# Loading W through GpSimd's queue and rearranging the start of a 1354-node graph kernel

## The chip, the cores and the metric

The kernel runs on one core of a Trainium2 chip. A core has five engines that run side by side, each through its own list of instructions: TensorE (PE in the profile), VectorE (DVE), ScalarE (ACT), GpSimd (POOL) and SyncE (SP), which mostly starts DMA transfers. The engines meet only at semaphores. The metric is the device time of one execution in microseconds (us). Before the change it is 216.85 us, the median of 3 runs (216.73 to 216.93).

## The reference

The adjacency matrix A is 1354 x 1354, x has 64 features per node. Cut to what matters:

```python
def _laplacian(A):
    d = jnp.sum(A, axis=-1)
    dinv = 1.0 / jnp.sqrt(d)
    return A * dinv[:, None] * dinv[None, :]

S = _laplacian(A)
P = seg = eye(N)
for i in range(2):                 # theta has two entries
    seg = seg @ S
    P = P + seg * sigmoid(theta)[i]
S = _laplacian(P)
S = where(rank in the row < 4, S, 0)     # the four largest of each row
out = layernorm(x + (S @ x) @ W.T + b)
```

The heavy part is the square of the scaled adjacency, one 1354 x 1354 x 1354 product. The projection of x by W is small; the kernel does it first, and gathers four rows of the projected x per node at the end.

## The kernel before, in words

The nodes are cut into 11 tiles of 128 rows (the last has 74). A tile t of A is summed by rows, and divided by the sums it becomes R. R is held as two fp16 parts: RH, the high part, and RL, what is left. The product of R with itself uses the three terms high x high, high x low and low x high, so `product(place, i, m, k, n)` is one term n of row tile i and inner tile k: three matmuls over 512, 512 and 330 columns of `acc` in PSUM. The stationary side of a product is a transposed block of R, held in RT. Tiles 0 and 1 are transposed by TensorE into the PSUM tile `tp` and copied from there to RT by ScalarE or VectorE; later tiles are transposed by DMA. FILLS lists the four groups of 8 blocks that TensorE transposes: 0 and 1 are the first and the second blocks of tile 0, 2 and 3 those of tile 1. The first half of `tp` takes groups 0 and 2, the second half groups 1 and 3 and, for a moment, block 0 of tile 0.

All order is written by hand: each engine's list is fixed, and semaphores hold it back. At the start this matters, because tiles of A are still arriving.

- SyncE issues the left half of tile 0 (L233), the transposed x (`xt_sb`, L234), the two halves of tile 1 and then the other tiles. ScalarE's own queue brings the right half of tile 0 (L395) and, behind it, W (`wt_sb`, L396).
- GpSimd makes the identity matrix (L316, L318), clears the padding of RL (L320) and then copies some columns of each tile from RH to RL (L326 to L328), which the DMA transposes need.
- VectorE runs `left_hi(t)`: the sum of the right half (L548), the sum and its reciprocal (L552, L554), and the left half of RH (L556, semaphore `hi_left`). Then comes RL (L535 in two halves for tile 0, L528 for the others, semaphore `lo_ready`). Between the two for tile 1 stands `fill(1)` (L541), the copy of tile 0's second blocks. Then come the copy of the projections (L566) and `fill(3)`, and after it tile 2: reciprocal (L517), RH (L522), RL (L528).
- ScalarE runs the sum of the left half (L375), the right half of RH (L380, `hi_right`), the copy of one block (L393), the copies `copy_first` (L386) of groups 0 and 2, and the row sums of later tiles (L362).
- TensorE first runs 48 matmuls on the identity whose result is not used (L783), then waits for `hi_left` of tile 0 and goes through transposes (L801, L803), products (L815) and projections (L828). Six projections, each two passes because the data are fp32, must be done before their copy L566, and that copy before anything is written to the second place of `acc`.

After tiles 0 and 1 TensorE handles inner tiles 2, 3, 4, 5, 6, 10, 7, 8, 9 in this order for row tiles 0 and 1, six terms per inner tile, then row tile after row tile. VectorE and ScalarE finish the rows of each, and VectorE finishes the last tile after TensorE's last product.

Of the kernel before, what the change touches and what calls it, by code (L numbers as in the profile page):

```python
# [6 lines left out]
def build_poly_top4_gnn(nc, x, x_t, adj, theta, w_t, b, out):  # L7
# [14 lines left out]
    ACT = mybir.ActivationFunctionType  # L22

    N, C = x.shape
    P = 128
# [36 lines left out]
    EPS = 1e-5  # L62
    WARM_UP = 12
    HY = T // 2 + 1
    Y_CUTS = (5, 6)
    SPLIT = 64
# [4 lines left out]
    with ctx:  # L71
# [76 lines left out]
        adj_landed = [sem(f"adj_landed{t}") for t in range(T)]  # L148
        small_landed = sem("small_landed")
        theta_landed = sem("theta_landed")  # L150
        b_landed = sem("b_landed")
# [20 lines left out]
        block_ready = sem("block_ready")  # L172
        block_copied = sem("block_copied")
        tp_copied = sem("tp_copied")
        rt_landed = [sem(f"rt_landed{t}") for t in range(NT, T)]
# [139 lines left out]
        def _(pool):  # L315
            nc.gpsimd.memset(ident[:, :], 0.0).then_inc(ident0, 1)  # L316
            pool.wait_ge(ident0, 1)
            nc.gpsimd.affine_select(out=ident[:, :], in_=ident[:, :], compare_op=ALU.not_equal, fill=1.0,  # L318
                                    base=0, pattern=[[-1, P]], channel_multiplier=1).then_inc(ident_ready, 1)
            nc.gpsimd.memset(RL[:, :, N:NL], 0.0).then_inc(cleared, 1)  # L320
            pool.wait_ge(cleared, 1)
# [36 lines left out]
        def _(act):  # L358
# [24 lines left out]
            def copy_first(t):  # L383
                act.wait_ge(tp_ready, 2 * t + 1)
                b = 1 if t == 0 else 0
                nc.scalar.activation(RT[:, b:8, t * P:(t + 1) * P],  # L386
                                     tp[:, 0, b * P:8 * P].rearrange("p (b c) -> p b c", c=P),
                                     ACT.Copy).then_inc(first_fill, 1)

            def copy_block():  # L390

                act.wait_ge(block_ready, 1)
                nc.scalar.activation(RT[:, 0, 0:P], tp[:, 1, 0:P], ACT.Copy).then_inc(block_copied, 1)  # L393

            act.dma_start(A[:, 0, HALF:N], adj[0:P, HALF:N]).then_inc(adj_landed[0], 16)  # L395
            act.dma_start(wt_sb, w_t[:, :]).then_inc(small_landed, 16)  # L396
            act.wait_ge(cols_set, 1)
# [4 lines left out]
            left_sum(1)  # L402
            copy_first(0)
            right_hi(1)
            row_sum(2)
            copy_first(1)
            for n in range(3, T):
# [87 lines left out]
        def _(dve):  # L495
# [66 lines left out]
            left_hi(1)  # L562
            fill(1)
            lo_part(1)
            dve.wait_ge(y_ready, HY)
# [213 lines left out]
        def _(pe):  # L779
# [9 lines left out]
            def transpose_blocks(f):  # L789

                t, b0, b1 = FILLS[f]
                if f in (2, 4):
                    pe.wait_ge(first_fill, f // 2)
                elif f in (3, 5):
                    pe.wait_ge(tp_copied, f // 2)
                for j in range(b0, b1):
# [28 lines left out]
            def project(pairs):  # L825

                for j in pairs:
                    nc.tensor.matmul(y_acc[:, j * 2 * C:(j + 1) * 2 * C], xt_sb[:, j * P:(j + 1) * P], wt_sb,  # L828
                                     start=True, stop=True).then_inc(y_ready, 1)

            pe.wait_ge(hi_left, 1)
            transpose_blocks(0)
            pe.wait_ge(block_copied, 1)
            product(0, 0, P, 0, 0)
            pe.wait_ge(small_landed, 32)
            project(range(Y_CUTS[0]))
            pe.wait_ge(lo_ready, at[0])
            product(0, 0, P, 0, 1)
            transpose_blocks(1)
            project(range(Y_CUTS[0], Y_CUTS[1]))  # L840
            pe.wait_ge(hi_left, 2)
            transpose_blocks(2)
            pe.wait_ge(first_fill, 1)
            product(0, 0, P, 1, 0)
            pe.wait_ge(tp_copied, 1)
            product(0, 0, P, 0, 2)
            product(0, 0, P, 1, 2)
# [5 lines left out]
            for k in range(2):  # L853
                product(1, 1, P, k, 0)
                product(1, 1, P, k, 1)
            pe.wait_ge(tp_copied, 2)
            for k in range(2):
# [170 lines left out]
```

## Time and profile before

| what | value |
|---|---|
| median of 3 runs | 216.85 us (216.73 to 216.93) |
| the profiled execution | 217.0 us, of which the span of the trace is 215.1 us |
| PE busy | 209.8 us, 98% of the span |
| DVE / ACT / POOL busy | 163.7 / 51.4 / 81.4 us |
| DMA | 19.56 MB, most of it in the first fifth of the span |

The span starts with the first instruction that the profiler has and ends with the last; 1.9 us of the execution's time lies around it. A row of the timeline merges neighbouring instructions of one kind, so that its duration runs from the start of the first to the end of the last. Ends of matmuls are modelled, so a stream of them is best read by its starts.

### The profile page before, as it was taken

The page shows a single profiled execution, that of the slowest core. Times are in us where ns is not written, and L with a number is a line of the kernel's source. Part 1 is how long each engine was busy: PE and PEld are TensorE (multiplying, and loading weights), DVE is VectorE, ACT ScalarE, POOL GpSimd, SP SyncE. Part 2 cuts the span into 40 slices and gives each one's busy share as a digit, 9 for nine tenths or more (in the row PEclk, how much of TensorE's full clock was granted, in tenths as well). Part 3 has the DMA queues.
Part 4 walks back from the last instruction along what each step waited for, and adds up shares of the span by engine and source line. Part 5 has one row for each costly group of instructions (what it writes and reads, how often), then busy time and mean ns, then how long its engine had stood idle before and what let it go on. Part 6 is the DMA issues. An engine that isn't in the chain of part 4 may idle for free.

```text
span 215.1 us, 3739 instructions
## 1 busy us (share of the span) xinstructions
PE 209.8 (98%) x1411; PEld 118.4 (55%) x1411; DVE 163.7 (76%) x289; ACT 51.4 (24%) x69; POOL 81.4 (38%) x108
## 2 busy tenths in 40 slices
PE   7999999999999999999999999999999999999993
PEld 6855555545555555555555555555558755545892
DVE  1997986099914999369999999999239239689995
ACT  4698979040002000002020020020020262100001
POOL 4447996000014000006666484664600602524270
PEclk9999999999999999999999999999999999999999
DMA  6999996999919700330010010100100100000010
GB/s 218 400 400 310 214 230 131 157 195 197 205 44 243 134 0 0 113 83 11 13 24 18 12 26 20 18 18 12 31 3 3 34 10 0 18 12 21 17 23 18
DMA packets 35882, 19.56 MB, mean 91 GB/s; under 512 B 32740, under 2 KB 32968, under 8 KB 35868
## 3 DMA queue, kind: packets, MB, share of 16 engines
q1 hardware_dynamic: 32670, 17.10, 33.3%
q0 software_dynamic: 1408, 1.44, 3.4%
q10 hardware_dynamic: 1790, 0.83, 1.4%
q8 instruction: 8, 0.13, 0.3%
q14 instruction: 6, 0.05, 0.1%
HBM read 11.79 MB, written 0.71 MB: 58 GB/s over the span
## 4 chain that ended last, share of the span: by engine, by line
PE 93%; DVE 4%; issue 1%; POOL 0%; ACT 0%; POOLq 0%; DVEq 0%
PE acc L815 83%; PE acc L898 4%; PE acc L783 2%; PE acc L892 2%; PE tp L803 1%; PE acc L828 1%; PE acc L907 1%; DVE row_b L671 1%; DVE row_b L768 1%; DVE prod L747 0%; DVE prod L749 0%; DVE prod L757 0%; DVE row_b L687 0%; DVE prod L754 0%; PE acc L905 0%
## 5 line engine op out<-in xcount | busy, mean ns | idle before, releaser
L815 PE MATMUL acc<-RH,RT 128*128 128x512 f16 (+3 forms) x672 | 143.3, 342 | 0.0
L815 PEld LDWEIGHTS acc<-RH,RT 128*128 (+1 forms) x672 | 64.4, 97 | 57.2 <-issue 0.8
L815 PE MATMUL acc<-RL,RT 128*128 128x512 f16 (+5 forms) x352 | 86.7, 341 | 0.0
L353 POOL DMA_INDIRECT row_b<-y_scratch,idx x44 | 50.3, 1144 | 83.7 <-DVE idx L658 69.3
L815 PEld LDWEIGHTS acc<-RL,RT 128*128 (+3 forms) x352 | 34.1, 97 | 29.7
L435 ACT ACTIVATE prod<-acc,t1s 128x1354 f32<-128x1354 f32 x8 | 11.1, 1386 | 56.9 <-PE acc L815 36.8
L635 DVE SCALAR_TENSOR_TENSOR prod<-A,c,prod 128x1354 f32<-128x1354 f32 (+1 forms) x9 | 14.5, 1609 | 13.4 <-ACT prod L435 7.3
L595 DVE SCALAR_TENSOR_TENSOR row_a<-A,row_b 128x1354 bf16<-128x1354 f32 (+1 forms) x11 | 16.5, 1563 | 7.2 <-DMA row_b<-col_scratch 7.2
L651 DVE TENSOR_TENSOR prod<-prod,row_a 128x1354 f32<-128x1354 f32 (+4 forms) x13 | 17.2, 1322 | 5.5 <-DMA row_a<-col_scratch 5.1
L595 DVE SCALAR_TENSOR_TENSOR row_b<-A,row_a 128x1354 bf16<-128x1354 f32 (+1 forms) x11 | 16.5, 1567 | 6.1 <-DMA row_a<-col_scratch 6.1
L528 DVE SCALAR_TENSOR_TENSOR RL<-A,rdS,RH 128x1354 f16<-128x1354 f32 (+1 forms) x10 | 16.7, 1667 | 3.3 <-ACT RH L370 3.3
L454 ACT ACTIVATE std<-mv,eps 128x1 f32<-128x1 f32 (+1 forms) x11 | 3.2, 292 | 61.7 <-DVE mv L681 60.1
L706 DVE MAX8 top<-prod 128x8 f32<-128x1354 f32 (+1 forms) x10 | 15.7, 1572 | 0.3
L658 DVE FIND_INDEX8 idx<-top,prod 128x8 uint32<-128x1354 f32 (+1 forms) x10 | 15.6, 1562 | 0.0
L327 POOL COPY RL<-RH 128x74 f16<-128x74 f16 (+1 forms) x11 | 12.8, 1160 | 0.0
L671 DVE SCALAR_TENSOR_TENSOR row_b<-row_b,wgt 128x64 f32<-128x64 f32 (+1 forms) x40 | 11.3, 283 | 1.1
L362 ACT ACTIVATE RH<-A 128x1354 f16<-128x1354 f32 (+1 forms) x9 | 11.8, 1317 | 0.0
L892 PE MATMUL acc<-RH,RT 128*32 128x512 f16 (+1 forms) x84 | 10.1, 355 | 0.0
L898 PE MATMUL acc<-RH,RT 128*32 128x450 f16 x42 | 10.0, 353 | 0.0
L335 POOL COPY RT<-RT 128x16 f16<-128x16 f16 x20 | 2.8, 198 | 15.7 <-SPq L276 15.7
L328 POOL COPY RL<-RH 128x20 f16<-128x20 f16 (+1 forms) x11 | 8.2, 747 | 0.0
L907 PE MATMUL acc<-RL,RT 128*16 128x512 f16 (+3 forms) x33 | 8.1, 353 | 0.0
(126 smaller groups left out, 150.6 us busy)
## 6 DMA issues: line engine op xcount, KB each, us to landing
A<-adj_dram SPq DMA_DIRECT2D x8, 677.0 KB, 11.7
row_a<-col_scratch SPq DMA_DIRECT2D x2, 677.0 KB, 5.1
row_b<-y_scratch,idx POOLq DMA_INDIRECT x44, 2.5
row_b<-col_scratch SPq DMA_DIRECT2D x1, 677.0 KB, 4.7
A<-adj_dram SPq DMA_DIRECT2D x2, 320.0 KB, 4.7
prod<-xt_dram SPq DMA_DIRECT2D x1, 384.0 KB, 4.5
A<-adj_dram ACTq DMA_DIRECT2D x1, 357.0 KB, 4.1
A<-adj_dram SPq DMA_DIRECT2D x1, 357.0 KB, 5.8
```

What stands on the lines that cost most here:

```text
L327: nc.gpsimd.tensor_copy(RL[0:m, t, N + K1:N + P], RH[0:m, t, c:N])
L353: pool.indirect_dma_start(z[0:P, q % 2, k, :], None, y_dram[:, :], bass.IndirectOffsetOnAxis(ap=idx[0:P, q % 2, k:k + 1], axis=0)).then_in ...
L528: nc.vector.scalar_tensor_tensor(out=RL[0:m, t, 0:N], in0=A[0:m, t, :], scalar=rdS[0:m, t:t + 1], in1=RH[0:m, t, :], op0=ALU.mult, op1=ALU ...
L595: nc.vector.scalar_tensor_tensor(out=halves[0:m, h, :], in0=A[0:m, t, :], scalar=1.0, in1=row[0:m, :], op0=ALU.mult, op1=ALU.mult, accum_o ...
L635: then(nc.vector.scalar_tensor_tensor(out=prod[0:m, s, :], in0=A[0:m, i, :], scalar=c0[0:m, i:i + 1], in1=prod[0:m, s, :], op0=ALU.mult, o ...
L651: then(nc.vector.tensor_tensor(place, place, row_a[0:m, a:z_], ALU.mult))
L658: nc.vector.max_index(idx[0:m, q % 2, :], top[0:m, :], prod[0:m, s, :]).then_inc(picked, 1)
L671: ins = nc.vector.scalar_tensor_tensor(out=o[0:m, s, :], in0=z[0:m, s, k, :], scalar=wgt[0:m, s, k:k + 1], in1=src, op0=ALU.mult, op1=ALU.add)
L706: then(nc.vector.max(top[0:m, :], prod[0:m, q % SLOTS, :]))
L815: last = nc.tensor.matmul(acc[0:m, place, to:to + z_ - a], RT[0:rows_k, block_k, bass.ds(i * P, m)], moving[0:rows_k, k, a:z_], start=k == ...
L892: nc.tensor.matmul(acc[r * STRIP:(r + 1) * STRIP, 0, a:z_], RT[0:rows_k, block_k, at_row:at_row + STRIP], moving[0:rows_k, k, a:z_], start ...
L898: return nc.tensor.matmul(acc[3 * STRIP:4 * STRIP, 0, r * BANK:r * BANK + SIDE], RT[0:rows_k, block_k, at_row:at_row + STRIP], moving[0:ro ...
```

## The change

W is issued from GpSimd's queue, after the identity matrix and ahead of the memset of RL, and has a semaphore of its own. The loop of unused matmuls is 9 times 4 long in place of 12 times 4. After it TensorE waits for W and for the transposed x, does two of the six projections (AHEAD) and one more unused matmul (GAP), and only then waits for `hi_left` of tile 0. The transposes of tile 0's second blocks stand ahead of its high x low product. These blocks are copied by ScalarE (`copy_rest`, a new function) and not by VectorE (`fill(1)`), and the product that uses them, term 2 of tile 0, moves ahead of tile 1's transposes. ScalarE does `copy_first(1)` ahead of the row sum of tile 2. VectorE makes tile 1's RL in two halves.

```diff
-    WARM_UP = 12
+    WARM_UP = 9
-    Y_CUTS = (5, 6)
+    Y_CUTS = (4, 6)
+    AHEAD = 2
+    GAP = 1
...
+            pool.dma_start(wt_sb, w_t[:, :]).then_inc(w_landed, 16)
             nc.gpsimd.memset(RL[:, :, N:NL], 0.0).then_inc(cleared, 1)
...
+            def copy_rest():
+
+                t, b0, b1 = FILLS[1]
+                act.wait_ge(tp_ready, 2)
+                nc.scalar.activation(RT[:, b0:b1, t * P:(t + 1) * P], tp[:, 1, :].rearrange("p (b c) -> p b c", c=P),
+                                     ACT.Copy).then_inc(rest_copied, 1)
...
-            act.dma_start(wt_sb, w_t[:, :]).then_inc(small_landed, 16)
...
             copy_first(0)
+            copy_rest()
             right_hi(1)
+            copy_first(1)
             row_sum(2)
-            copy_first(1)
...
             left_hi(1)
-            fill(1)
-            lo_part(1)
+            lo_half(1, 0, HALF, hi_left)
+            lo_half(1, HALF, N, hi_right).then_inc(lo_ready, 1)
...
-                if f in (2, 4):
-                    pe.wait_ge(first_fill, f // 2)
-                elif f in (3, 5):
-                    pe.wait_ge(tp_copied, f // 2)
+                if f == 2:
+                    pe.wait_ge(first_fill, 1)
+                elif f == 3:
+                    pe.wait_ge(rest_copied, 1)
...
+            pe.wait_ge(w_landed, 16)
+            pe.wait_ge(small_landed, 16)
+            project(range(AHEAD))
+            for _ in range(GAP):
+                idle_matmul()
             pe.wait_ge(hi_left, 1)
             transpose_blocks(0)
             pe.wait_ge(block_copied, 1)
             product(0, 0, P, 0, 0)
-            pe.wait_ge(small_landed, 32)
-            project(range(Y_CUTS[0]))
+            project(range(AHEAD, Y_CUTS[0]))
             pe.wait_ge(lo_ready, at[0])
+            transpose_blocks(1)
             product(0, 0, P, 0, 1)
-            transpose_blocks(1)
             project(range(Y_CUTS[0], Y_CUTS[1]))
+            pe.wait_ge(rest_copied, 1)
+            product(0, 0, P, 0, 2)
             pe.wait_ge(hi_left, 2)
             transpose_blocks(2)
             pe.wait_ge(first_fill, 1)
             product(0, 0, P, 1, 0)
-            pe.wait_ge(tp_copied, 1)
-            product(0, 0, P, 0, 2)
             product(0, 0, P, 1, 2)
             pe.wait_ge(lo_ready, at[1])
             transpose_blocks(3)
...
-            pe.wait_ge(tp_copied, 2)
+            pe.wait_ge(tp_copied, 1)
```

TensorE's list before, behind the first product of tile 0 (L803 are transposes, L815 products, L828 projections; `acc<-RL,RT` is the high x low term):

```order
L828 MATMUL acc<-prod 128x128 [waits small_landed]
L828 MATMUL acc<-prod 128x128 x4
L815 MATMUL acc<-RL,RT 128x512 [waits lo_ready]
L815 MATMUL acc<-RL,RT 128x512
L815 MATMUL acc<-RL,RT 128x330
L803 MATMUL tp<-ident,RH 128x128 x2
L803 MATMUL tp<-ident,RL 128x128 x6
L828 MATMUL acc<-prod 128x128
L803 MATMUL tp<-ident,RH 128x128 [waits first_fill,hi_left]
```

And in the changed kernel, whose lines are some 12 further down (L815 are now transposes, L827 products, L840 projections):

```order
L840 MATMUL acc<-prod 128x128 x2
L815 MATMUL tp<-ident,RH 128x128 [waits lo_ready]
L815 MATMUL tp<-ident,RH 128x128
L815 MATMUL tp<-ident,RL 128x128 x6
L827 MATMUL acc<-RL,RT 128x512 x2
L827 MATMUL acc<-RL,RT 128x330
L840 MATMUL acc<-prod 128x128 x2
L827 MATMUL acc<-RH,RT 128x512 [waits rest_copied]
L827 MATMUL acc<-RH,RT 128x512
L827 MATMUL acc<-RH,RT 128x330
L815 MATMUL tp<-ident,RH 128x128 [waits first_fill,hi_left]
```

Two projections have gone from this stretch, the transposes have moved ahead of the high x low product, and a product that waits for ScalarE's copy now stands ahead of tile 1's transposes.

ScalarE's list before, from the sum of tile 1's left half on:

```order
L375 ACTIVATE RH,dS<-A 128x640 [waits left_landed1]
L386 ACTIVATE RT<-tp 128x7x128 [waits tp_ready]
L380 ACTIVATE RH<-A,rdS 128x714 [waits rd_ready]
L362 ACTIVATE RH,dS<-A 128x1354 [waits adj_landed2]
L386 ACTIVATE RT<-tp 128x8x128 [waits tp_ready]
L362 ACTIVATE RH,dS<-A 128x1354 [waits adj_landed3]
```

And in the changed kernel (L399 is `copy_rest`, L391 `copy_first`, L385 `right_hi`, L367 the row sum):

```order
L380 ACTIVATE RH,dS<-A 128x640 [waits left_landed1]
L391 ACTIVATE RT<-tp 128x7x128 [waits tp_ready]
L399 ACTIVATE RT<-tp 128x8x128 [waits tp_ready]
L385 ACTIVATE RH<-A,rdS 128x714 [waits rd_ready]
L391 ACTIVATE RT<-tp 128x8x128 [waits tp_ready]
L367 ACTIVATE RH,dS<-A 128x1354 [waits adj_landed2]
L367 ACTIVATE RH,dS<-A 128x1354 [waits adj_landed3]
```

A copy of eight blocks has come in ahead of `right_hi(1)`, and the row sum of tile 2 now stands behind both copies.

## Rows read from the trace of the kernel before

**Rows 1.** The page: the span, and busy time of the engines.
```profile
span 215.1 us, 3739 instructions
PE 209.8 (98%) x1411; PEld 118.4 (55%) x1411; DVE 163.7 (76%) x289; ACT 51.4 (24%) x69; POOL 81.4 (38%) x108
```

**Rows 2.** The chain that ended last, in order: start us, us, what.
```profile
1.58 5.32 PE acc L783 x48
...
8.31 1.11 PE acc L828 x10
9.42 0.57 PE acc L815 x3
9.99 0.45 PE tp L803 x8
...
13.46 144.30 PE acc L815 x753
```

**Rows 3.** Timeline, first 7 us: start, us, engine, line, what, idle before.
```profile
1.17 0.28 POOL L318 TENSOR_SCALAR_AFFINE_SELECT ident<-ident 128x128 f16<-128x128 f16 x1 [0.25 <-POOL ident L316]
1.41 1.76 POOL L320 MEMSET RL<- 128x2002 f16 x1
4.95 0.90 DVE L548 SCALAR_TENSOR_TENSOR RH<-A 128x714 f16<-128x714 f32 x1 [3.85 <-DMA A<-adj_dram]
6.29 0.56 DVE L556 TENSOR_SCALAR RH<-A,rdS 128x640 f16<-128x640 f32 x1
6.88 1.76 DVE L535 SCALAR_TENSOR_TENSOR RL<-A,rdS,RH 128x640 f16<-128x640 f32 x2
```

**Rows 4.** DMA issues: line's target and source, count, KB, us to landing.
```profile
prod<-xt_dram SPq DMA_DIRECT2D x1, 384.0 KB, 4.5
prod<-wt_dram ACTq DMA_DIRECT2D x1, 64.0 KB, 5.0
```

**Rows 5.** GpSimd's own transfers, the gathers of L353: ns of one, then landing.
```profile
L353 POOL DMA_INDIRECT row_b<-y_scratch,idx x44: 938/962/1691, 98.1 to 208.6; - x44
DMA to landing us min/median/max: 2.3/2.5/3.9
```

**Rows 6.** Stretches: us, PE, PEld, DVE, ACT, POOL busy, PEclk, DMA, GB/s.
```profile
3.60:5.60 2.00, 2.00 (x21) 2.00 (x20) 0.65 (x1) 0.83 (x2) 0.00 (x0) 1.00 1.02 376
```

**Rows 7.** Timeline from tile 0's first copy to the second hi part.
```profile
7.23 0.28 ACT L393 ACTIVATE RT<-tp 128x128 f16<-128x128 f16 x1
7.56 0.75 PE L815 MATMUL acc<-RH,RT 128*128 128x512 f16 x3
8.12 0.91 ACT L386 ACTIVATE RT<-tp 128x896 f16<-128x896 f16 x1
9.93 0.89 ACT L380 ACTIVATE RH<-A,rdS 128x714 f16<-128x714 f32 x1 [0.90 <-DVE rdS L554]
```

**Rows 8.** Timeline from VectorE's fill to the second place of acc.
```profile
10.48 0.69 DVE L541 COPY RT<-tp 128x1024 f16<-128x1024 f16 x1
10.73 1.31 ACT L362 ACTIVATE RH<-A 128x1354 f16<-128x1354 f32 x1
11.09 1.70 DVE L528 SCALAR_TENSOR_TENSOR RL<-A,rdS,RH 128x1354 f16<-128x1354 f32 x1
12.04 1.00 ACT L386 ACTIVATE RT<-tp 128x1024 f16<-128x1024 f16 x1
12.71 0.94 DVE L566 COPY prod<-acc 128x768 f32<-128x768 f32 x1
13.87 0.73 PE L815 MATMUL acc<-RH,RT 128*128 128x512 f16 x3
14.35 0.93 DVE L522 TENSOR_SCALAR RH<-A,rdS 128x1354 f16<-128x1354 f32 x1
15.32 1.68 DVE L528 SCALAR_TENSOR_TENSOR RL<-A,rdS,RH 128x1354 f16<-128x1354 f32 x1
17.10 1.42 ACT L370 ACTIVATE RH<-A,rdS 128x1354 f16<-128x1354 f32 x1 [1.43 <-DVE rdS L517]
```

More of the change, by code:

```diff
@@ L149, in build_poly_top4_gnn @@
         small_landed = sem("small_landed")
+        w_landed = sem("w_landed")
         theta_landed = sem("theta_landed")
@@ L173, in build_poly_top4_gnn @@
         block_copied = sem("block_copied")
+        rest_copied = sem("rest_copied")
         tp_copied = sem("tp_copied")
```

## The prediction

> **What bounds the kernel now.** I read the page first: PE is busy for 209.8 of the 215.1 us of the span [rows 1]. Then the chain of work that ended last: from 1.58 us on it lies on PE, and from 13.46 us it is one unbroken piece of 753 matmuls, 144.30 us long [rows 2]. So whatever brings that piece forward brings the end forward by as much, and nothing done for VectorE, ScalarE or the queues counts unless PE waits for it. The change touches only the start, so the question is when PE begins its first work in the second place of acc, the row at 13.87 us [rows 8]; there, with tile 1 done, all dense work begins.
>
> Next, how full PE is from the first transposes (6.90 us, the end of the warm-up piece [rows 2]) to 13.87, which is 6.97 us. Prices per piece from the chain: eight transposes 0.45, three matmuls of a product 0.57, ten projection passes 1.11, so 0.22 for one projection of two passes [rows 2]. The work is four groups of transposes (1.80), six products (3.42) and six projections (1.33), together 6.55. Only 0.42 us is waiting or slow running. The whole change can therefore give at most what it takes out of the stretch (two projections, 0.44) plus that 0.42, or 0.86.
>
> **Two projections ahead of tile 0.** The warm-up is 48 matmuls in 5.32 us, 0.11 each [rows 2]. 128 columns in that time is the 1.2 GHz level, although the granted clock in the row of that stretch reads 1.00 [rows 6]; the transposes behind it take 0.45 / 8 = 0.056, the 2.4 GHz level. 36 matmuls end at about 1.58 + 36 x 0.107 = 5.4. Then PE waits for x and W. x lands at 1.17 + 4.5 = 5.7 (its issue stands just behind the one of tile 0's left half; 4.5 from [rows 4]). W is not in the trace as a direct transfer from GpSimd. Its bounds: issued at 1.45, behind the identity [rows 3], plus the shortest landing of GpSimd's gathers 2.3 gives 3.8; plus the 5.0 that W took on ScalarE's queue [rows 4] gives 6.5. I take the long gather, 3.9 [rows 5], so 5.4: the first gather of a run is among the slow ones, and the DMA engines are full (share 1.02 [rows 6]). Then x decides, at 5.7. Four passes at half pace cost 4 x 0.22 = 0.89 and the extra matmul 0.11, so PE is ready again at 6.7, ahead of the transposes at 6.90. Cover: 0.2 us; a W later than 5.9 delays everything one for one. Had W stayed where it was (1.19 + 5.0 = 6.2) the cover would be gone. Gain in the stretch: 0.44.
>
> **W on another queue.** GpSimd's issue takes about 0.96 (the median [rows 5]), so the memset of 1.76 us [rows 3] ends at 4.3 and not at 3.2; GpSimd's next work comes past 7 us, so this costs nothing. The packets of W do cost: before, they followed the right half of tile 0 on one queue; now they may pass it. 64 KB at the 376 GB/s of that stretch [rows 6] is 0.17 us, by which VectorE's first sum (4.95 [rows 3]) can start later, and the whole chain behind it. Bounds 0 and 0.17, from a W that comes wholly behind the half and one wholly ahead; I take 0.1.
> The Trainium skill, DMA: Bandwidth & Descriptors, section "SWDGE vs HWDGE vs iDMA", says that an SDMA engine goes round between its queues, and that GpSimd's queue is a different one from those of SyncE and ScalarE. By that rule W's packets mix with tile 0's and the term would be nearer 0.17; no row of before shows this pair of queues at once.
>
> **The rearranged middle**, worked through in time, without that 0.1. Tile 0's first product starts at 7.56, as before, since it waits for a copy that hangs on VectorE and ScalarE (7.23 + 0.28 [rows 7]). It ends at 8.14, two projections take it to 8.58, and the second transposes wait for RL of tile 0: 6.88 + 1.76 = 8.64 [rows 3], so 8.70 with the hop. They are issued until 9.15, and the last one's result is there at about 9.32. PE goes on with the high x low product (to 9.72) and two projections (to 10.16). ScalarE is free from 9.03 (8.12 + 0.91 [rows 7]), so `copy_rest` runs from 9.35 for 1.00, as the other copy of 8 blocks does [rows 8], to 10.35. PE waits for it: 10.16 to 10.40. **That is the new wait, 0.24 us**, and it eats half of the gain. The product goes to 10.97. `right_hi(1)` was at 9.93 [rows 7] and is now queued behind the copy: 10.27 + 0.89 = 11.16, which reaches PE at 11.2; the sixth transpose of tile 1 would be issued at 11.25, so it just doesn't wait. Transposes to 11.42, two products to 12.56.
>
> VectorE meanwhile loses the fill of 0.69 us (10.48 [rows 8]). Its left half of tile 1's RL runs from 10.50 and the right half, which needs 11.16, from 11.35, together 1.76 as for tile 0, so tile 1's RL is there at 12.3 in place of 12.79 (11.09 + 1.70). PE comes at 12.56 and doesn't wait. Transposes to 13.01, the last product of the stretch to **13.58**. The copy of the projections starts at 12.25 and takes 0.94, to 13.2, so it no longer delays the second place. 13.87 - 13.58 = 0.29; less 0.1 for W's packets gives 0.19.
>
> **Does the gain survive tile 2?** PE gets there six products later, at 17.0, before at 13.87 + 6 x 0.574 = 17.3. RL of tile 2 was ready at 15.32 + 1.68 = 17.00 [rows 8]. ScalarE's order now is copy_first(1) (waits for tile 1's transposes, 11.6 to 12.6) and then the row sum of tile 2, which was at 10.73 [rows 8] and is now at about 12.5 to 13.95 with its read-out. VectorE's fill of tile 1 ends at 13.9 and its reciprocal thus starts at 14.0 where it started at 14.17. So of VectorE's 0.69 only 0.17 is left here: RL of tile 2 at 16.83, seen by PE at 16.9. Slack 0.15, no stall. Tile 3 hangs on L370 at 17.10, which moves with it; PE needs it 3.4 us later with over 0.3 us to spare. ScalarE's later start of its next row sums is absorbed by its idle 1.43 us before L370 [rows 8].
>
> **Sum.** 216.85 - 0.44 + 0.24 - 0.09 (the remainder of the old waits) + 0.1 = 216.66; I say 216.7. The profiled execution was 217.0, 1.9 more than its span, and would become 216.8; it is 0.15 above the median of the runs.
>
> **The rivals.** The measurement of this kernel tells 0.2%, 0.43 us, from no change.
> - *Forecast and its neighbours*: gain 0 to 0.43, or a small loss where copy, W's packets and tile 2's slack all come out badly (0.24 grows to 0.5 if `copy_rest` starts late). Chance 0.76, all of it within 0.2%.
> - *The clock is not raised in time, slower.* Before, PE is busy without a gap from 1.58 to 6.90; now there is a gap at 5.4, passes at the low level, and one more gap at 6.7. If PE stays at 1.2 GHz past 7.2 us, its work goes at half pace. The price is half of the extra low stretch. Its longest would be a second one as long as the first, 5.6 us, so 2.8 us; a middle value is 1.4, so 218.1. It decides from 1.25 us of extra low stretch on (0.62 lost against 0.19 gained). For it: the gap is real. Against it: both gaps together are some 0.5 us. Chance 0.09.
> The Trainium skill, TensorE: Matmul & The Clock Gate, section "What's actually happening", says that throttled is the default state and that recent activity of the PE releases it. That rule speaks against thinning out the warm-up; if it held here with no tolerance the sum would be this rival's 218.1.
> - *W is late, slower.* At W = 6.5 PE is free at 7.5 in place of 6.9: 0.6 lost, 0.29 gained, 217.2, still within 0.2%. It decides only from W at 6.65 on, beyond the bound, if GpSimd's first transfer takes longer than all 44 gathers. Chance 0.05.
> - *The waits vanish, faster.* `copy_rest` costs PE nothing and the old waits go: 0.44 + most of 0.42, so 216.85 - 0.65 = 216.2. Against it, the copy is 1.00 us and PE has 0.84 us of other work for it after the transposes' result. Chance 0.10.
> - *The move of W does nothing*: x holds PE until 5.7 anyway; true, but W must not come after it, so this doesn't change the time.
>
> **Numbers.** 216.7; range 216.2 to 217.3, from the case of no waits up to W at its bound with a little of the clock. Faster by over 0.2% 0.10, within 0.76, slower 0.14.
>
> **What the profile would show.** Warm-up x36 and four passes of the projection before 6.9. First transposes at 6.9 to 7.1. A wait of PE for ScalarE's copy of about 0.24 at 10.2. Tile 1's RL ready at 12.3 to 12.5. The second place of acc starts at 13.6 to 13.8 in place of 13.87. PE dense from there. It is wrong if transposes or projections after 7.3 take 0.11 and 0.22 apiece and pass (clock), if W's semaphore comes after 5.9, or if PE waits at tile 2, near 17 us.

## The result and the profile after

The changed kernel takes 218.24 us (median of 14 executions, 216.84 to 218.55) against 216.83 before (14 executions, 216.66 to 217.02). The ratio is 1.0045, interval 1.0032 to 1.0058: slower, by little, but clear of no change. It is taken from all the executions and not from the two medians, which alone would give 1.0065; so do the ratios below. The median hides two groups. Six executions lie at 216.84 to 217.33 and eight at 218.22 to 218.55, with nothing between them. The profiled one, 218.35 with a span of 216.4, is of the upper group.

The chain that ended last in the changed kernel answers to [rows 2] (start us, us, what):

```profile
1.69 5.11 DMA prod<-wt_dram
6.85 1.22 PE acc L840 x4
8.28 0.75 PE tp L815 x7
9.03 1.01 PE acc L827 x3
10.04 0.44 PE acc L840 x4
...
10.96 1.03 ACT RT L399
...
14.84 144.30 PE acc L827 x753
```

The dense piece is the same 144.30 us long, but starts at 14.84 where it started at 13.46. At its head stand two links that the chain before did not have: the transfer of W, and ScalarE's copy. The timeline of the same stretch answers to [rows 3], [rows 7] and [rows 8] (L795 unused matmuls, L840 projections, L815 transposes, L827 products, L399 the new copy):

```profile
1.59 4.04 PE L795 MATMUL acc<-ident 128*128 128x128 f16 x36 [1.59 <-POOL ident L322]
1.69 0.73 POOL L324 DMA_DIRECT2D prod<-wt_dram  x1 [0.23 <-issue]
4.94 0.90 DVE L560 SCALAR_TENSOR_TENSOR RH<-A 128x714 f16<-128x714 f32 x1 [3.83 <-DMA A<-adj_dram]
6.28 0.55 DVE L568 TENSOR_SCALAR RH<-A,rdS 128x640 f16<-128x640 f32 x1
6.85 1.22 PE L840 MATMUL acc<-prod 128*128 128x128 f32 x4 [1.22 <-DMA prod<-wt_dram]
8.07 0.95 PE L815 MATMUL tp<-ident,RH 128*128 128x128 f16 x7
8.82 1.22 PE L827 MATMUL acc<-RH,RT 128*128 128x512 f16 x3
9.87 0.61 PE L840 MATMUL acc<-prod 128*128 128x128 f32 x4
10.96 1.02 ACT L399 ACTIVATE RT<-tp 128x1024 f16<-128x1024 f16 x1 [0.85 <-PE tp L815]
12.04 0.33 PEld L827 LDWEIGHTS acc<-RH,RT 128*128 128x128 f16 x3 [0.29 <-ACT RT L399]
12.80 0.96 DVE L547 SCALAR_TENSOR_TENSOR RL<-A,rdS,RH 128x714 f16<-128x714 f32 x1 [1.40 <-ACT RH L385]
15.24 0.73 PE L827 MATMUL acc<-RH,RT 128*128 128x512 f16 x3
```

Read it from the top. VectorE's data for tile 0 are there at 6.83, as before. TensorE ended its unused matmuls at 5.4 (by their starts; the modelled end is 5.6) and sat idle until W came at 6.80; only then did it do the two projections, so that the transposes began a good microsecond late. And everything until about 9.8 runs at the lower level: four projection passes take 1.22 us there and 0.61 at 9.87, a product 1.22 where the one of before took 0.75 [rows 7]. Before, the change of level came between 6.9 and 7.5 us. The granted clock is no help here: it reads 1.00 all through, as in [rows 6]. The level is read off the pace: the transposes at 8.07 start 0.107 us apart, as they do in a profile further down where the granted clock reads 0.50.

A second profile of the very same kernel, taken later, fell in the lower group (217.01 us). The same rows there:

```profile
6.86 0.71 PE L840 MATMUL acc<-prod 128*128 128x128 f32 x4 [1.46 <-DMA prod<-wt_dram]
...
7.52 0.55 PE L815 MATMUL tp<-ident,RH 128*128 128x128 f16 x7
8.05 0.75 PE L827 MATMUL acc<-RH,RT 128*128 128x512 f16 x3
8.63 0.61 PE L840 MATMUL acc<-prod 128*128 128x128 f32 x4
...
10.80 0.33 PEld L827 LDWEIGHTS acc<-RH,RT 128*128 128x128 f16 x3 [0.29 <-ACT RT L399]
...
14.00 0.73 PE L827 MATMUL acc<-RH,RT 128*128 128x512 f16 x3
```

W is as late, the wait for the copy is the same 0.29, but TensorE is at the 2.4 GHz level. The second place of acc starts at 14.00 and not at 15.24. These 1.24 us are nearly all of the 1.34 between the two executions. So there are two losses: a small one also in the lower group (14.00 in place of the 13.58 to 13.68 of the prediction, and of 13.87 before; the group lies about 217.0, where before is 216.83), and one of 1.2 to 1.5 us in more than half of them.

### The profile page after: what moved, and what is told of

It is laid out like the page before. It is cut to its first block, busy times and chain, and to the rows that moved or that the text cites. A ratio compares the mean times of both kernels' runs of the same rounds, so it can differ in the third digit from the quotient of the medians.

```text
span 216.4 us, 3712 instructions
## 1 busy us (share of the span) xinstructions
PE 209.8 (97%) x1400; PEld 118.2 (55%) x1400; DVE 163.4 (76%) x289; ACT 52.4 (24%) x70; POOL 82.6 (38%) x109
## 4 chain that ended last, share of the span: by engine, by line
PE 90%; DVE 4%; DMA 2%; issue 1%; ACT 1%; POOL 0%; POOLq 0%; DVEq 0%
PE acc L827 83%; PE acc L914 4%; DMA prod<-wt_dram 2%; PE acc L908 2%; PE tp L815 1%; PE acc L840 1%; PE acc L923 1%; DVE row_b L683 1%; DVE row_b L780 0%; ACT RT L399 0%; DVE prod L759 0%; DVE prod L761 0%; DVE prod L769 0%; DVE row_b L699 0%; DVE prod L766 0%
## 5 line engine op out<-in xcount | busy, mean ns | idle before, releaser
L827 PE MATMUL acc<-RH,RT 128*128 128x512 f16 (+3 forms) x672 | 144.0, 343 | 0.1
L827 PEld LDWEIGHTS acc<-RH,RT 128*128 (+1 forms) x672 | 64.6, 98 | 57.4 <-issue 1.1
L827 PE MATMUL acc<-RL,RT 128*128 128x512 f16 (+5 forms) x352 | 86.7, 341 | 0.0
L827 PEld LDWEIGHTS acc<-RL,RT 128*128 (+3 forms) x352 | 34.1, 97 | 29.7
L540 DVE SCALAR_TENSOR_TENSOR RL<-A,rdS,RH 128x1354 f16<-128x1354 f32 (+1 forms) x9 | 15.0, 1664 | 3.4 <-ACT RH L375 3.3
L367 ACT ACTIVATE RH<-A 128x1354 f16<-128x1354 f32 (+1 forms) x9 | 11.8, 1317 | 0.0
L331 POOL COPY RL<-RH 128x54 f16<-128x54 f16 (+1 forms) x11 | 4.2, 379 | 11.7 <-ACT RH L385 6.5
```

What stands on the lines that cost most here:

```text
L540: nc.vector.scalar_tensor_tensor(out=RL[0:m, t, 0:N], in0=A[0:m, t, :], scalar=rdS[0:m, t:t + 1], in1=RH[0:m, t, :], op0=ALU.mult, op1=ALU ...
L827: last = nc.tensor.matmul(acc[0:m, place, to:to + z_ - a], RT[0:rows_k, block_k, bass.ds(i * P, m)], moving[0:rows_k, k, a:z_], start=k == ...
```

## The experiments

All times are medians of the runs of one job; the kernel before was run beside each, at 216.73 or 216.74, never above 217.11.

**W back on ScalarE's queue**, all else as changed.

```diff
-            pool.dma_start(wt_sb, w_t[:, :]).then_inc(w_landed, 16)
...
+            act.dma_start(wt_sb, w_t[:, :]).then_inc(w_landed, 16)
```

> The changed kernel with W issued from ScalarE's queue again, all else as changed. In the profile of the changed kernel W lands 5.11 us after its issue at 1.69, so at 6.80, and the first projection starts at 6.85; before, on ScalarE's queue, it landed at 6.2. Theory (W comes too late through GpSimd, and the hole in TensorE's work from 5.4 to 6.85 also puts off the rise of its clock from 7.2 to 9.8 us): here W lands at about 6.2, the hole shrinks to 0.8 us, tile 0's transposes start at 7.3 in place of 7.96, and the median falls from 218.24 to 216.9 to 217.3. Rival A (the slow executions come from the rearranged middle, ScalarE's copy and the wait for it): no change, 218.2. Rival B (the hole of 0.8 us is enough to put off the clock): the time still falls in two groups 1.3 us apart.

216.69 us (216.35 to 218.15, 12 executions), ratio 1.0012 (0.9995 to 1.0029). Nine executions at 216.35 to 216.73, three at 217.93 to 218.15. W landed 4.7 us after its issue and the projections started at 5.91. The median fell further than theory said (216.9 to 217.3): W came at 5.9 and not at 6.2. The late W is a cost of its own, 0.3 to 0.4 us between the lower groups, and rival B holds too: the shorter hole still makes an upper group, in three of 12 executions. Rival A, as it stood, is out, since the median fell with the middle unchanged; whether the middle takes part in the upper group is settled only by the runs without it, further down.

**The memset behind W's issue moved to VectorE.**

```diff
-            nc.gpsimd.memset(RL[:, :, N:NL], 0.0).then_inc(cleared, 1)
...
+            nc.vector.memset(RL[:, :, N:NL], 0.0).then_inc(cleared, 1)
```

> The changed kernel with the memset of RL's padding on VectorE, so that nothing stands behind W's issue in GpSimd's list. In the changed kernel the packets of W start at 5.3 us, 2.9 after the issue ends (2.42), where those of the gathers start 0.7 after theirs; GpSimd runs the memset from 2.42 to 4.21 in between. Theory 1 (the memset holds back the descriptors or the start of W's transfer): W lands at 4.5 to 5.6, the projections start at 5.8 when x is there, and the time is that of the prediction, 216.5 to 216.8. Theory 2 (the packets wait for room on DMA engines that are full, or the first transfer of the queue is slow): W still lands at 6.5 to 6.9 and the time is that of the changed kernel, 218.2.

217.22 us (216.89 to 218.86, 11 executions, four of them above 218.3), ratio 1.0039 (1.0019 to 1.0059). W landed 5.5 us after its issue, so theory 1 is wrong: the memset behind the issue does not hold W back. Theory 2 has the landing right within 0.3 us, the time only for the four. The profile, of an execution at 218.74, shows by the way what a hole can do:

```profile
7.22 0.71 PE L840 MATMUL acc<-prod 128*128 128x128 f32 x4 [1.93 <-DMA prod<-wt_dram]
```

Stretches of that kernel (busy time of PE, PEld, DVE, ACT, POOL; then the granted clock, DMA share and GB/s):

```profile
5.00:8.10 3.10, 1.17 (x16) 0.98 (x14) 2.96 (x7) 1.13 (x4) 0.98 (x2) 1.00 0.97 345
8.30:11.50 3.20, 3.20 (x19) 2.35 (x17) 2.77 (x7) 1.61 (x5) 0.34 (x2) 0.50 0.99 403
11.70:13.70 2.00, 2.00 (x19) 1.44 (x18) 0.40 (x1) 1.57 (x2) 0.30 (x1) 1.00 1.01 420
```

Here the clock was up already, at 2.4 GHz: four passes take 0.71 us at 7.22, where they took 1.22 in the changed kernel's first profile. TensorE was busy for only 1.17 of 3.10 us, because W came at 7.2, and then the granted clock is 0.50, the 1.2 GHz level, while TensorE is full. It is up again at 11.7. So the clock can rise late, as in the changed kernel's profile, and it can also be taken back. The second seems to be the rarer way into the upper group: two of the four here have a mean granted clock of 0.991 and 0.992, the other two 0.996 and 0.997, and the eight of the changed kernel's first 14 have 0.996 or 0.997.

**48 unused matmuls again**, all else as changed (WARM_UP = 12).

> The changed kernel with 48 unused matmuls as before in place of 36, so that TensorE works until 6.7 us; W still lands at 6.8. Theory (two costs: W late, and a clock that rises late because of the hole): the hole is gone, the clock rises at 7.2 or earlier in every execution, the upper group at 218.2 to 218.6 disappears and all executions lie at 216.8 to 217.3; the transposes start at 7.4 to 7.8. Rival (the two groups are W landing at two different times, or something in the middle): both groups stay, median near 218.2.

217.18 us (216.91 to 217.44, 11 executions), ratio 1.0016 (1.0007 to 1.0025). The upper group is gone; two executions lie just above the 217.3 that I had set. The profile of that kernel:

```profile
1.59 4.84 PE L795 MATMUL acc<-ident 128*128 128x128 f16 x48 [1.59 <-POOL ident L322]
7.20 0.71 PE L840 MATMUL acc<-prod 128*128 128x128 f32 x4 [0.77 <-DMA prod<-wt_dram]
```

W came at 7.2, later still than in the changed kernel, with the middle and the fp32 projections as changed. Twelve more unused matmuls that compute nothing take 1.1 us off the median. What is left over before is 0.45 us: the price of the late W, less what the rest of the change gives.

**W alone**: the kernel before, with W from GpSimd's queue.

```diff
+            pool.dma_start(wt_sb, w_t[:, :]).then_inc(w_landed, 16)
             nc.gpsimd.memset(RL[:, :, N:NL], 0.0).then_inc(cleared, 1)
...
-            act.dma_start(wt_sb, w_t[:, :]).then_inc(small_landed, 16)
...
-            pe.wait_ge(small_landed, 32)
+            pe.wait_ge(w_landed, 16)
+            pe.wait_ge(small_landed, 16)
```

> The kernel before with one thing changed: W is issued from GpSimd's queue, with a semaphore of its own. TensorE needs W only at 8.14 there. Theory: W lands at about 6.8, nobody waits, the time is that of before, 216.83 within 0.15; tile 0's first sum on VectorE starts at 4.95 as before, since W's packets come only past 5 us. Rival (W's packets take room from tile 0's halves): VectorE starts at 5.05 to 5.12 and the time is 0.1 to 0.2 higher.

216.75 us (216.56 to 216.97, 11 executions), ratio 0.9997 (0.9988 to 1.0006). As the theory says: W is as late (5.1 us), and nobody waits for it. W's packets cost tile 0 nothing (VectorE's first sum starts at 4.88).

**W as GpSimd's first work.**

```diff
+            pool.dma_start(wt_sb, w_t[:, :]).then_inc(w_landed, 16)
             nc.gpsimd.memset(ident[:, :], 0.0).then_inc(ident0, 1)
...
-            pool.dma_start(wt_sb, w_t[:, :]).then_inc(w_landed, 16)
```

> The changed kernel with W's issue as GpSimd's very first work, ahead of the identity, so it is issued about 1 us earlier and into DMA engines that still hold less. Its time is not the point (the unused matmuls start later too), only where W's packets and its landing lie. In three runs with W on GpSimd's queue the packets started at 5.34 to 5.55 us whatever stood behind the issue. Theory 1 (a fixed delay of some 3.7 us from the issue to the packets, since it is the first transfer of that queue): issue at 0.7, packets at 4.4, landing at 5.8. Theory 2 (the packets wait while the engines work off the halves of tile 0 and x, which end at 5.4 to 5.6): packets at 5.3 to 5.6 again, landing at 6.6 to 7.2, the same as before.

One execution, 217.39 us. The issue started at 1.25, only 0.44 earlier than in the changed kernel, and W landed 4.6 us later. Packets by queue (q0 is GpSimd's), first in the changed kernel from 5.3 to 7 us, up to where it has none:

```profile
q1 hardware_dynamic: 249, 0.63, 93.6%
q0 software_dynamic: 32, 0.07, 10.0%
```

and in this one already from 4.6 to 6 us:

```profile
q1 hardware_dynamic: 150, 0.35, 77.4%
q0 software_dynamic: 32, 0.07, 13.0%
```

All 32 packets lie in these stretches. An issue 0.44 earlier brings packets 0.7 earlier, while x's and tile 1's packets are still on the engines. That speaks for a delay that goes with the issue (3.4 us here, 3.7 in the changed kernel), and against packets that wait until the others are through.

**A small transfer ahead of W's.**

```diff
+            pool.dma_start(spare[:, :], w_t[:, 0:16]).then_inc(spare_landed, 16)
             pool.dma_start(wt_sb, w_t[:, :]).then_inc(w_landed, 16)
```

> The changed kernel with one small transfer (128 rows of 64 bytes into a tile that nothing uses) issued from GpSimd's queue ahead of W. W's own issue then starts near 2.5 us. With W as the first transfer its packets started 3.65 us after the issue (5.34 against 1.69), and 3.36 after it where it was issued at 1.25; a gather in the middle of the kernel takes 1.6. Theory 1 (the first transfer of that queue pays 2 us once): the small one's packets start near 5.3, W's near 5.4 or sooner. Theory 2 (every transfer from GpSimd takes 3.4 to 3.7 us to its packets while the other queues are full): W's packets start at 5.9 to 6.2 and W lands at 7.2 or later.

One execution, 219.17 us; in it TensorE waited longest of all, 2.2 us. Issues of that kernel (KB, us to landing):

```profile
prod<-wt_dram POOLq DMA_DIRECT2D x1, 64.0 KB, 5.1
spare<-wt_dram POOLq DMA_DIRECT2D x1, 8.0 KB, 4.7
```

The small one takes 4.7 us, and W behind it, issued at 2.44, again 5.1, so it lands at 7.5. Theory 2's numbers hold (W's packets from 5.91, 3.5 us after its issue). But this does not put theory 1, a price paid once by the first transfer, out: the small one's packets start at 5.57 and the last of its data at 5.90, and W's follow at once, so that W may have been ready earlier and have stood behind the small one. Nor is it shown that the cause is the other queues' load.

**40 unused matmuls, W on ScalarE's queue** (WARM_UP = 10 beside the first experiment's edit).

> W on ScalarE's queue and 40 unused matmuls (10 times 4) in place of 36; the rest as in the changed kernel. With 36 and W on that queue 3 of 12 executions lay near 218.0 and 9 at 216.35 to 216.73. Theory (holes in TensorE's work ahead of tile 0 put off the rise of the clock, or take the clock back down; the shorter the hole, the rarer): the hole of 0.65 us shrinks to 0.2 to 0.4 us, none or one execution in twelve lies above 217.5, and the median is 216.5 to 216.7, 0.1 to 0.2 under the kernel before. Rival (the upper group comes from W's landing time, which changes from run to run): the share above 217.5 stays a quarter.

216.63 us (216.41 to 216.91, 11 executions), ratio 0.9996 (0.9987 to 1.0005). Four unused matmuls more and no execution in the upper group. Eleven executions alone would not tell 3 of 12 from none; the two experiments at the end add 23 of the same kind.

**The middle alone**: W on ScalarE's queue, 48 unused matmuls, no projection ahead.

```diff
-            pe.wait_ge(w_landed, 16)
-            pe.wait_ge(small_landed, 16)
-            project(range(AHEAD))
-            for _ in range(GAP):
-                idle_matmul()
             pe.wait_ge(hi_left, 1)
...
-            project(range(AHEAD, Y_CUTS[0]))
+            pe.wait_ge(w_landed, 16)
+            pe.wait_ge(small_landed, 16)
+            project(range(Y_CUTS[0]))
```

> Only the rearranged middle: 48 unused matmuls, W on ScalarE's queue, no projection ahead of tile 0 (four after the first product, two later), tile 0's second blocks copied by ScalarE and their product moved up, tile 1's low part in halves. By the prediction's own working carried over, the copy now has 0.2 us of wait for it and two projections more stand in the stretch: second place of acc at 13.8 to 13.9, so 216.75 to 216.9, no difference from before, all in one group. Rival (the new wait and the late row sum of tile 2 cost more than was reckoned): 217.1 or more.

216.79 us (216.65 to 216.91, 11 executions), ratio 1.0002 (0.9993 to 1.0011): no difference, as carried over from the prediction's working (the second place of acc starts at 13.60, earlier than reckoned).

**The hole alone**: the kernel before with WARM_UP = 9, run twice on different chips.

> The kernel before with 36 unused matmuls in place of 48 and nothing else: a hole in TensorE's work from 5.4 to 6.9 us, with W and the middle as before. Theory (the hole alone makes the slow executions): two groups, one at 216.7 to 217.0 and one 1.1 to 1.6 us above, a fifth to two thirds of the executions in the upper one. Rival (it takes the late W or the new middle): one group at 216.8, as before.

> The kernel before with 36 unused matmuls once more, on the same chip as the two others of this set. First time 1 of 12 executions lay above 218. Theory P (the hole alone is mostly harmless): 0 to 2 of 11 again. Rival (the share was chance or the chip's, the hole alone does it): 4 or more.

The first time 216.72 us (ratio 1.0008, 0.9996 to 1.0020), with one of 12 executions at 218.13 and one at 217.40. The second time 217.30 (ratio 1.0028, 1.0007 to 1.0050), with six of 12 at 217.93 to 218.53, and the other six at 216.51 to 216.67. So the first time misled, and the second run's rival holds: the short warm-up alone does it. The profile of the second, of an execution at 218.53 (L783 unused, L803 transposes, L815 products, L828 projections, as in the kernel before):

```profile
6.67 0.29 PE L801 MATMUL tp<-ident,RH 128*128 128x128 f16 x1 [1.05 <-DVE RH L556]
6.75 0.95 PE L803 MATMUL tp<-ident,RH 128*128 128x128 f16 x7
7.50 1.33 PE L815 MATMUL acc<-RH,RT 128*128 128x512 f16 x3
8.63 2.34 PE L828 MATMUL acc<-prod 128*128 128x128 f32 x10
```

and the stretch around it, in which the granted clock again reads 1.00:

```profile
7.00:10.90 3.90, 3.90 (x21) 3.28 (x20) 3.15 (x7) 3.10 (x6) 2.38 (x5) 1.00 1.01 399
```

The same row of the kernel before:

```profile
8.14 1.28 PE L828 MATMUL acc<-prod 128*128 128x128 f32 x10
```

Ten passes take 2.34 us here and 1.28 before, with no late W, no new wait and no edit but the twelve matmuls that are missing.

**Unused matmuls in place of the two projections**, behind the same wait for W, also run twice.

```diff
-            project(range(AHEAD))
-            for _ in range(GAP):
+            for _ in range(8 + GAP):
                 idle_matmul()
...
-            project(range(AHEAD, Y_CUTS[0]))
+            project(range(Y_CUTS[0]))
```

> The changed kernel with nine unused matmuls at the place of the two projections and one unused matmul, behind the same waits, so the hole in TensorE's work from 5.4 to 6.85 us is the same; the projections stand four after the first product and two later. The hole alone (36 unused matmuls in the kernel before) put only 1 or 2 of 12 executions up by 1 us, the changed kernel 8 of 14. Theory P (the fp32 projections behind the hole do less to bring the clock up than fp16 matmuls that fill the same time): 0 to 2 of 11 to 12 executions above 218, the lower group at 217.1 to 217.5. Theory H (the hole with the late start of tile 0 is what counts, whatever TensorE runs behind it): 4 to 8 of them above 218.

> Unused fp16 matmuls in place of the two projections behind the hole, once more. First time 3 of 9 above 218.5, the lower group at 217.3 to 217.9. Theory P in its strict form (only fp32 passes do harm): 0 to 2 of 11. Theory H (a late tile 0 behind the hole does as much harm, whatever runs there): 4 to 8 of 11.

First 217.61 us, three of nine executions at 218.59 to 219.18 and the others at 217.26 to 217.94. Then 218.92 us, all four of its executions at 218.71 to 219.10. The three of nine lay between the two theories; together it is seven of 13: the fp32 projections are not what does the harm.

**The changed kernel again.**

> The changed kernel once more, on the same chip as the one with unused matmuls in place of the projections. Both theories: two groups, near 217.0 and near 218.4, with a third to two thirds of the executions in the upper one. If nearly none are there, the share depends on the chip and the comparison of shares says nothing.

218.53 us; four of six executions at 218.48 to 218.98, two at 216.83 and 217.01. With the first 14 that is 12 of 20.

**Projections ahead alone**: the middle of before, with W from GpSimd's queue, 36 unused matmuls and the two projections ahead.

```diff
-    WARM_UP = 12
+    WARM_UP = 9
...
+            pe.wait_ge(w_landed, 16)
+            pe.wait_ge(small_landed, 16)
+            project(range(2))
+            idle_matmul()
             pe.wait_ge(hi_left, 1)
```

> The kernel before with W from GpSimd's queue, 36 unused matmuls, and two projections and one unused matmul ahead of tile 0 behind the wait for W; the middle is that of before. Theory P (hole plus fp32 projections behind it make the upper group): 4 to 8 of 11 executions about 1.3 us above the lower group, as in the changed kernel. Theory M (the rearranged middle takes part): 0 to 2 of 11. The lower group in both cases at 216.8 to 217.1: W costs some 0.6, the two projections give 0.44 back.

218.14 us (216.64 to 218.80, 12 executions), ratio 1.0045 (1.0022 to 1.0067); seven at 218.04 or more, the others at 216.64 to 217.04. The upper group does not need the rearranged middle.

**One projection ahead in place of two.**

```diff
-    WARM_UP = 9
-    Y_CUTS = (4, 6)
-    AHEAD = 2
-    GAP = 1
+    WARM_UP = 10
+    Y_CUTS = (3, 6)
+    AHEAD = 1
+    GAP = 5
```

> W on ScalarE's queue, 40 unused matmuls, one projection ahead of tile 0 in place of two (then two after the first product, three after the high x low product) and five unused matmuls behind it in place of one. Theory (the second projection brings nothing, because TensorE waits 0.24 to 0.29 us for ScalarE's copy anyway, and one projection more there fills that wait): second place of acc as with two ahead, median 216.5 to 216.7, no execution in an upper group. Rival (each projection ahead is worth its 0.22): 216.8 to 216.9.

216.53 us (216.33 to 216.91, 11 executions), ratio 0.9992 (0.9983 to 1.0001). Where the changed kernel waits for the copy, this one has a third projection:

```profile
9.41 1.02 ACT L398 ACTIVATE RT<-tp 128x1024 f16<-128x1024 f16 x1 [0.20 <-PE tp L815]
...
9.78 0.83 PE L840 MATMUL acc<-prod 128*128 128x128 f32 x6
...
10.49 0.75 PE L827 MATMUL acc<-RH,RT 128*128 128x512 f16 x3
```

Six passes from 9.78 reach to about 10.45, and the product that needs the copy follows at 10.49. Nothing measurable is lost by keeping the second projection back.

**The same with 44 unused matmuls** (WARM_UP = 11, GAP = 2).

> W on ScalarE's queue, 44 unused matmuls, one projection and two unused matmuls ahead of tile 0, two projections after the first product and three after the high x low one. With 40 and five unused ones it took 216.53 against 216.73 before. Theory (the hole is closed there already, so closing it further gives nothing, and 44 matmuls at the low level end at 6.3, so that the projection ends at 6.75, ahead of tile 0): 216.4 to 216.65, one group. Rival (tile 0 is held up by the longer list when the clock is low): 216.7 to 216.9.

216.51 us (216.30 to 217.51, 12 executions), ratio 0.9993 (0.9984 to 1.0002). Eleven executions at 216.30 to 216.67, one at 217.51. This version and the one before it are 1.7 us better than the changed kernel. Against the kernel before their medians are 0.20 and 0.23 lower, but each interval just takes in no change.

How often an execution fell in the upper group (above 217.9; for the unused matmuls in place of projections above 218.5, since their lower group lies higher):

| kernel | TensorE ahead of tile 0 | upper group |
|---|---|---|
| 48 unused (late W; W alone; middle alone) | 0.8, 0.4 and 0.2 us idle from 6.4 on, the clock being up | 0 of 33 |
| 40 or 44 unused, W on ScalarE's queue | 0.4 us idle in one profile, none in two | 0 of 34 |
| 36, W on ScalarE's queue | 0.4 us idle, then projections | 3 of 12 |
| 36, nothing else | 1.0 to 1.4 us idle | 7 of 24 |
| 36, late W, projections ahead (changed kernel; middle of before) | 1.2 to 1.5 us idle, then projections | 19 of 32 |
| 36, late W, unused matmuls | the same, then unused matmuls | 7 of 13 |
| 36, W at 7.2, memset on VectorE | 1.9 us idle, then projections | 4 of 11 |

The idle times are those of the profiles, one or two for each kernel. The kernel before was run 127 times in all, beside these, and never took more than 217.11. The two kinds do not stand on different chips: each of the four chips on which these runs were made had both, with 0 of 22 for 40 or more unused matmuls against 7 of 23 for 36, 0 of 22 against one of 12, 0 of 11 against 7 of 15 and 0 of 12 against 17 of 28.

The profiles show when the pace of the matmuls changes to the 2.4 GHz level. In the 11 profiles of executions outside the upper group it is between 4.4 and 5.8 us in nine, and at 7.2 in two, one of them the kernel before. (The run with W as GpSimd's first work, whose matmuls start 1.3 us later and which took 217.39, has it at 8.3.) In the six of the upper group it is between 9.8 and 11.0 us in four, and in two, with 1.9 and 2.2 us idle, it is at 4.8 or 4.9, and the level is down again from 8.2 or 8.3 to 11.6 or 11.7. So in one and the same kernel the rise comes at different times. With 48 unused matmuls either of the first two times costs next to nothing, since TensorE has nothing else to do until 6.9. In all six profiles of the upper group real work runs at half pace after that. The length of the hole alone does not sort the rows: 0.8 us behind 48 unused matmuls did no harm in 11 executions, 0.4 behind 36 did in three of 12. Whether it is the idle time or the missing work that counts, no run here tells apart.

## Why the prediction was wrong

I forecast 216.7 and put 0.76 on no difference; the measured 218.24 lies outside my range.

- **What bounds the kernel: right.** The dense piece of 753 matmuls is 144.30 us long in both profiles, and all that happened lies in where it starts.
- **"I take the long gather, 3.9, so 5.4", with 6.5 as the bound: wrong, and the first step that failed.** The issue started at 1.69 and not at 1.45, and W landed 5.0 to 5.5 us after it, at 6.7 to 7.2 (6.8 in both profiles of the changed kernel). The gathers' landings [rows 5] did not bound it from above: they run in the middle of the kernel, where the other queues have little to do (DMA share 0.09 from 98 to 120 us), and this one at its start. The hidden premise was that GpSimd's delay is the same everywhere. The cover of 0.2 us that I had reckoned was gone at 5.9. Left on ScalarE's queue W was there at 5.9 (its issue at 1.2, 4.7 to landing): the move itself made it 0.9 later. The rival "W is late", from 6.65 on, with a chance of 0.05, thus came true in its condition. Its price was a little high: at 6.8 it makes TensorE free at 7.8; it was free at 7.46 in the lower group, where the passes ran at the high level, and at 7.96 in the upper one. The lower group at 217.0 and the long warm-up with the late W at 217.18 (1.0016) both lie within 0.2% of before, so W alone would not have broken the forecast.
- **"Against it: both gaps together are some 0.5 us": the step that made the forecast wrong.** The clock was the right mechanism, but stood there as a rival with a chance far too low. I gave 0.09; it took 12 of 20 executions, and so the median. Its 218.1 is close to the median of 218.24, but by luck: 1.4 us was merely the middle of 0 to 2.8. What the profiles show is a rise at 9.8 us in one execution and at 5.0 in the other, and 1.34 us between them. My argument against it rested on W at 5.4; TensorE idled for 1.2 to 1.5 us. So the first failed step fed the second. But it was also wrong by itself: with W on ScalarE's queue, and 0.4 us idle in the profile, three of 12 executions were up. The cut of the warm-up was costed as free, covered by the wait for x, while the runs with 40 and more show what it does: it keeps real work from running at the lower level. Both signs that I had named for being wrong, the slow pace after 7.3 and W after 5.9, are in the profile.
- **The Trainium skill's rule** (TensorE: Matmul & The Clock Gate, "What's actually happening"), that throttled is the default and activity releases it, pointed to this. The runs agree: 36 unused matmuls in place of 48 and nothing else put 7 of 24 executions 1.3 to 1.9 us up.
- **W's packets, 0.1 us: wrong in size, no cost.** VectorE's first sum starts at 4.94 (4.95 before [rows 3]), and W alone gives 0.9997. The packets came after tile 0's. The Trainium skill's rule that an engine goes round between its queues (DMA: Bandwidth & Descriptors, "SWDGE vs HWDGE vs iDMA") is neither borne out nor refuted by this: there was nothing of tile 0 left to mix with.
- **The new wait for `copy_rest`, 0.24: right.** It is 0.29 in both profiles of the changed kernel. The middle alone moves the time by 0.06 us (216.79 against 216.73), inside its interval.
- **Tile 2: right.** Neither profile of the changed kernel has a wait of PE there.
- **Two projections ahead, 0.44 less the 0.24 of the copy: too much.** With W on ScalarE's queue and 40 unused matmuls the whole change gives 0.10 (216.63 against 216.73), which its interval does not tell from nothing. The second projection ahead shows no worth: one gives 216.53. I had the reason in the sum (0.44 given, 0.24 taken back by the copy) without drawing it.

What stays open: the share of the upper group is higher where W is late (30 of 56 executions in the last three lines of the table) than with the short warm-up alone (7 of 24, one of 12 on one chip and six of 12 on the other). These numbers hardly show a difference: on the one chip that had both, six of 12 stand beside seven of 12 with the projections ahead and four of four with the unused matmuls. Why the rise comes at one time in one execution and at another in the next is not shown either. Why GpSimd's transfers take so long at the start is also open; shown is only that it isn't the memset behind them.

## What to carry to other kernels

Matmuls that compute nothing ahead of the first work are not free time to be filled with something that has to wait: cut them only if what takes their place is there in time in every execution, and price the cut by the dense work that would run at the lower clock. A landing time measured in a quiet part of a kernel is no upper bound for the same queue in a full one. When a change touches the start, take a dozen executions and look at their groups before reading the median or one profile.

## What the runs showed that was not expected

- A transfer of 64 KB from GpSimd's queue at the start of the kernel lands 4.6 to 5.5 us after its issue begins, one of 8 KB after 4.7, while the gathers of the same queue later take 2.3 to 3.9 [rows 5].
- TensorE's clock does not only rise late, it can fall again when the real work has just begun: 1.00 until 8.1 us, 0.50 from 8.3 to 11.5, 1.00 again, in an execution in which TensorE idled for 1.9 us.
- The granted clock reads 1.00 in the first microseconds [rows 6] although matmuls of 128 columns start 0.107 us apart, and 1.00 from 7.0 to 10.9 us in the short warm-up's profile although the passes go at half pace. Ahead of the first rise in these traces only the pace of the matmuls tells the level.
